# First attention of a fused decoder layer: values through 32-column tiles, part sums through DRAM, output product last

## What was changed

The values of phase 3 are computed with `cbd` as the stationary operand (32 columns) and the exponentials moving 512 columns at a time, into four 32-row tiles of one PSUM bank: 8 matmuls for 64. The result has heads and queries along the free axis. ACT copies the bank to `pvs`, four DMAs write it to a DRAM scratch, and two DMAs read it back with head and latent on the partitions (`num3`, and `den` repeated for the 4 latents). DVE inverts `den`, sums the three parts and multiplies, which gives `ctxT` with no transpose on PE. The product with `mout` stands last in PE's step, `x1` behind the cross attention's division on DVE. `x1c` and `gv` move to the next step: on ACT the first exponential stands ahead of them, on PE `p4_gv` goes behind the scores. POOL negates the mean before it computes the deviation, and takes the residual from a load of its own. The load of `q_scr` becomes 2 DMAs for 6.

```diff
-        cbd = two("cbd", [P, NPART, 2, LAT + 1], BF16)
+        cbd = two("cbd", [P, 32], BF16)
...
 # SyncE
+                def p3_out(n, u):
...
+                    sp.wait_ge(s["pvs"], done(n, u))
+                    for t in range(4):
+                        sp.dma_start(c_scr[u][8 * t:8 * t + 8].rearrange("h r q -> r h q"),
+                                     pvs[u][32 * t:32 * t + CROWS, :].rearrange("r (h q) -> r h q", h=8)).then_inc(c_out[u], 16)
+                def p3_in(n, u):
+                    sp.wait_ge(c_out[u], nth(n, 4))
...
+                    sp.dma_start(num3[:].rearrange("p k x -> p (k x)"),
+                                 c_scr[u][:, 0:CROWS - 2, :].rearrange("h (j m) q -> h j (m q)", j=LAT)).then_inc(c_in[u], 16)
+                    sp.dma_start(den[:], c_scr[u][:, CROWS - 2:CROWS, :].rearrange("h b q -> h (b q)").unsqueeze(1)
+                                 .broadcast_to([H, LAT, P])).then_inc(c_in[u], 16)
...
 # ScalarE
-                def p3_ctx(n, u):
-                    act.wait_ge(s["ctxTb"], done(n, u))
-                    nc.scalar.copy(ctxT[0:64, :], M[1][0:64, 0:P]).then_inc(s["ctx_lo"], 1)
-                    nc.scalar.copy(ctxT[64:128, :], M[2][64:128, 0:P]).then_inc(s["ctx_hi"], 1)
+                def p3_sums(n, u):
+                    act.wait_ge(s["pv0"], done(n, u))
+                    nc.scalar.copy(pvs[u][:], M[1][:]).then_inc(s["pvs"], 1)
...
+                if n[3] is not None:
+                    p3_exp(n[3], 1 - r, 1)
+                if n[4] is not None:
+                    p3_center(n[4], r)
                 if n[4] is not None:
                     p4_gv(n[4], r)
-                if n[3] is not None:
-                    p3_exp(n[3], 1 - r, 1)
                 if n[1] is not None:
                     p1_q(n[1], 1 - r)
...
+                if n[3] is not None:
+                    p3_sums(n[3], 1 - r)
                 if n[4] is not None:
                     p4_exp(n[4], r, 1)
-                if n[3] is not None:
-                    p3_ctx(n[3], 1 - r)
-                if n[4] is not None:
-                    p4_weights(n[4], r)
                 if n[0] is not None:
                     p0_xT(n[0], r)
-                if n[3] is not None:
-                    p3_center(n[3], 1 - r)
+                if n[4] is not None:
+                    p4_weights(n[4], r)
...
 # VectorE, p3_ctx
-                    dve.wait_ge(s["pv0"], done(n, u))
-                    nc.vector.tensor_reduce(pv5[:]..., M[1][:, 0:HP * NPART * 2 * (LAT + 1)]..., AX_X, ALU.add)
+                    dve.wait_ge(c_in[u], nth(n, 2))
+                    nc.vector.reciprocal(rden0[:], den[:]).then_inc(s["rden0"], 1)
+                    nc.vector.tensor_reduce(num[:], num3[:].rearrange("p k x -> p x k"), AX_X, ALU.add).then_inc(s["num"], 1)
...
+                    nc.vector.tensor_tensor(ctxT[:], num[:], rden0[:], ALU.mult).then_inc(s["ctxT"], 1)
...
-                if n[3] is not None:
-                    p3_ctx(n[3], 1 - r)
                 if n[0] is not None:
                     p0_xn(n[0], r)
...
-                if n[3] is not None:
-                    p3_x1(n[3], 1 - r)
                 if n[1] is not None:
                     p2_max(n[1], 1 - r, 1)
+                if n[3] is not None:
+                    p3_ctx(n[3], 1 - r)
+                if n[4] is not None:
+                    p4_values(n[4], r)
+                if n[3] is not None:
+                    p3_x1(n[3], 1 - r)
                 if n[4] is not None:
                     p4_x2(n[4], r)
...
 # TensorE
+                def p3_values(n, u):
...
+                    pe.wait_ge(s["p0l_1"], done(n, u))
+                    pe.wait_ge(s["p0l_0"], done(n, u))
+                    pe.wait_ge(s["p0l_pool"], done(n, u))
+                    for part in (p0h, p0l):
+                        for t in range(4):
+                            ins = mm(M[1][32 * t:32 * t + 32, :], cbd[u][:], part[:, 512 * t:512 * t + 512],
+                                     start=(part is p0h), stop=(part is p0l))
+                    ins.then_inc(s["pv0"], 1)
...
+                if n[3] is not None:
+                    p3_values(n[3], 1 - r)
                 if n[5] is not None and not ends:
                     p5_ffn(n[5], 1 - r, 2)
-                if n[3] is not None:
-                    p3_values(n[3], 1 - r, 1)
-                if n[3] is not None:
-                    p3_values(n[3], 1 - r, 0)
-                if n[5] is not None and not ends:
                     p5_ffn(n[5], 1 - r, 3)
                 if n[4] is not None:
                     p4_turn(n[4], r, 0)
-                if n[3] is not None:
-                    p3_ctxT(n[3], 1 - r)
                 if n[0] is not None:
                     p0_xT(n[0], r)
                 if n[4] is not None:
                     p4_turn(n[4], r, 1)
-                if n[3] is not None:
-                    p3_out(n[3], 1 - r)
                 if n[1] is not None:
                     p2_scores(n[1], 1 - r, 1)
                 if n[4] is not None:
                     p4_skip(n[4], r)
                 if n[4] is not None:
                     p4_values(n[4], r)
+                if n[3] is not None:
+                    p3_out(n[3], 1 - r)
```

More of the change, by code:

```diff
@@ L43 @@
 KALL = KROWS + NPART
+CROWS = 2 * (NPART * LAT + 1)
 LN_TOP = 15 * 0.6931471805599453
@@ L134, in decoder @@
         p0 = sb("p0", [P, H * S])
+        pvs = two("pvs", [P, 512])
         p0h = sb("p0h", [P, H * S], F16)
         p0l = sb("p0l", [P, H * S], F16)
-        pv5 = sb("pv5", [P, HP, 2, LAT + 1])
         lntop = sb("lntop", [P, 1])
-        rden0 = sb("rden0", [P, 2, HP])
-        ctxn = sb("ctxn", [P, 2, HP, LAT])
+        num3 = sb("num3", [P, NPART, P])
+        num = sb("num", [P, P])
+        den = sb("den", [P, P])
+        rden0 = sb("rden0", [P, P])
         ctxT = sb("ctxT", [P, P])
@@ L168, in decoder @@
         q_scr = [nc.dram_tensor(f"q_scr{u}", (2 * NPART, P, S), BF16, kind="Internal").ap() for u in range(2)]
+        c_scr = [nc.dram_tensor(f"c_scr{u}", (H, CROWS, S), F32, kind="Internal").ap() for u in range(2)]
         m_scr = [nc.dram_tensor(f"m_scr{u}", (2 * NPART * HP, P), BF16, kind="Internal").ap() for u in range(2)]
@@ L184, in decoder @@
         ld_x = [sem(f"s_xin{u}") for u in range(2)]
+        ld_r = [sem(f"s_xres{u}") for u in range(2)]
         ld_c = [sem(f"s_cin{u}") for u in range(2)]
@@ L187, in decoder @@
         q_in = [sem(f"s_qin{u}") for u in range(2)]
+        c_out = [sem(f"s_cout{u}") for u in range(2)]
+        c_in = [sem(f"s_cback{u}") for u in range(2)]
         m_out = [sem(f"s_mout{u}") for u in range(2)]
@@ L262, in p0_load, with p2_load @@
                     sp.nop(nofuse=True)
-                    sp.wait_ge(s["x0b"], done(n, u, 2))
-                    sp.nop(nofuse=True)
                     sp.dma_start(xin[u][:], x_d[bass.ds((n * 2 + u) * P, P), :]).then_inc(ld_x[u], 16)
+                def p2_load(n, u):
+                    if has(n, u, 2):
+                        sp.wait_ge(s["x1"], done(n, u, 2))
+                        sp.nop(nofuse=True)
+                    sp.dma_start(x0b[u][:], x_d[bass.ds((n * 2 + u) * P, P), :]).then_inc(ld_r[u], 16)
                 def p2_out(n, u):
@@ L283, in p1_out @@
                     if has(n, u, 2):
-                        sp.wait_ge(q_in[u], nth(n - 1, 6))
+                        sp.wait_ge(q_in[u], nth(n - 1, 2))
                         sp.nop(nofuse=True)
@@ L299, in p1_in @@
                         rows = q_scr[u][NPART * b:NPART * (b + 1)].rearrange("a (j h) q -> (a j) (h q)", j=LAT)
-                        for part in range(NPART):
-                            r0 = 64 * b + part * NPART * LAT
-                            sp.dma_start(qst[u][r0:r0 + NPART * LAT, :], rows).then_inc(q_in[u], 16)
+                        sp.dma_start(qst[u][64 * b:64 * b + KROWS, :],
+                                     rows.unsqueeze(0).broadcast_to([NPART, NPART * LAT, H * S])).then_inc(q_in[u], 16)
+                def p3_out(n, u):
+                    if has(n, u, 2):
+                        sp.wait_ge(c_in[u], nth(n - 1, 2))
+                        sp.nop(nofuse=True)
+                    sp.wait_ge(s["pvs"], done(n, u))
+                    sp.nop(nofuse=True)
+                    for t in range(4):
[3 more added lines that the diff above has]
+                    sp.wait_ge(c_out[u], nth(n, 4))
+                    sp.nop(nofuse=True)
+                    if has(n, u, 1):
+                        sp.wait_ge(s["ctxT"], done(n, u, 1))
+                        sp.nop(nofuse=True)
+                    sp.dma_start(num3[:].rearrange("p k x -> p (k x)"),
+                                 c_scr[u][:, 0:CROWS - 2, :].rearrange("h (j m) q -> h j (m q)", j=LAT)).then_inc(c_in[u], 16)
+                    sp.dma_start(den[:], c_scr[u][:, CROWS - 2:CROWS, :].rearrange("h b q -> h (b q)").unsqueeze(1)
```

(91 more changed lines are left out.)

51 lines of the change are left out of this document (19 added, 32 removed).

## The computation

```python
def _L0_attn_ref(x, Wq_d, bq_d, W_qk, b_qk, Wkv_d, bkv_d, Wv_u, bv_u, Wo, bo):
    C_q = x @ Wq_d + bq_d                       # 12 wide
    C_kv = x @ Wkv_d + bkv_d                    # 4 wide
    q = (C_q @ W_qk + b_qk).reshape(b, s, 32, 4)
    scores = einsum('bqhd,bkd->bhqk', q, C_kv) / sqrt(4)
    attn = softmax(scores, axis=-1)
    V = (C_kv @ Wv_u + bv_u).reshape(b, s, 32, 16)
    out = einsum('bhqk,bkhd->bqhd', attn, V).reshape(b, s, 512)
    return out @ Wo + bo
x = x + _L0_attn_ref(layernorm(x), ...)
x = x + _L0_xattn_ref(layernorm(x), ctx_1024, ...)
x = x + _L0_ffn_ref(layernorm(x), ...)
```

## The kernel as it stood

| | before |
|---|---|
| time, median of 3 runs | 328.81 us (326.85 to 330.98) |
| the profiled execution: time, span | 328.44 us, 326.7 us |
| PE busy | 280.2 us (86%) |
| PE weight loads | 187.8 us (57%) |
| DVE busy | 217.9 us (67%) |
| ACT busy | 181.8 us (56%) |
| POOL busy | 171.7 us (53%) |
| mean granted PE clock | 0.968 of full |
| DMA, mean of the span | 62 GB/s, 20.17 MB |

### Its profile

The page is one execution under the profiler, slowest core; times in us unless marked ns, Lnnn a source line. Parts: engine busy times, 40 slices in busy tenths (PEclk is TensorE's granted clock), DMA queues, the critical chain, the costliest instruction groups (busy, mean ns, idle before and its releaser), DMA issues.

```text
span 326.7 us, 8512 instructions
## 1 busy us (share of the span) xinstructions
PE 280.2 (86%) x2901; PEld 187.8 (57%) x2901; DVE 217.9 (67%) x404; ACT 181.8 (56%) x401; POOL 171.7 (53%) x374
## 2 busy tenths in 40 slices
PE   4597676878899999999999999999999999898785
PEld 3454454646566666566656665666566656555554
DVE  5304144458758787878787878787878786766633
ACT  2220245363838585858585848484848484937340
POOL 5303425362737575757575757575757575625122
PEclk9999599589979999999999999999999999999999
DMA  5850302110212222122222222222222212010000
GB/s 133 206 180 8 108 12 55 37 43 21 63 67 52 76 55 77 52 76 55 75 52 74 52 74 52 74 52 76 52 74 52 74 21 77 13 43 3 32 34 32
DMA packets 31404, 20.17 MB, mean 62 GB/s; under 512 B 22429, under 2 KB 24750, under 8 KB 31378
## 3 DMA queue, kind: packets, MB, share of 16 engines
q1 hardware_dynamic: 28770, 18.25, 20.1%
q10 hardware_dynamic: 2608, 1.58, 1.6%
HBM read 13.67 MB, written 6.16 MB: 61 GB/s over the span
## 4 chain that ended last, share of the span: by engine, by line
POOL 22%; PE 16%; DVE 14%; issue 14%; ACT 6%; DMA 1%; POOLq 1%; ACTq 1%; DVEq 0%; SPq 0%
POOL p0l L447 6%; PE bank L1130 4%; ACT p L609 3%; DVE st L821 3%; DVE x L819 3%; DVE pv L795 3%; POOL nmx L464 2%; PE bank L1012 2%; PE bank L1120 2%; PE bank L1203 2%; PE bank L1104 2%; PE wide L1162 2%; POOL rs L381 2%; POOL qcp L407 2%; POOL qr L403 2%
## 5 line engine op out<-in xcount | busy, mean ns | idle before, releaser
L1203 PE MATMUL bank<-weff,x2T 128*128 128x512 f32 x120 | 60.5, 622 | 0.8 <-ACT x2s L668 0.8
L785 DVE TENSOR_REDUCE mx<-wide 128x16 f32<-128x1024 f32 x32 | 39.2, 1224 | 18.4 <-PE wide L1051 18.0
L379 POOL TENSOR_TENSOR ve<-mv,epsc 128x1 f32<-128x1 f32 x32 | 6.0, 189 | 66.1 <-DVE mv L826 66.1
L609 ACT ACTIVATE p<-wide,lntop 128x1024 f32<-128x1024 f32 x32 | 35.8, 1120 | 3.3 <-PE wide L1082 3.2
L643 ACT ACTIVATE ex<-wide,nmx 128x128 f32<-128x128 f32 x128 | 34.7, 381 | 5.3 <-POOL nmx L464 5.2
L653 ACT ACTIVATE x1c<-x,nmean 128x512 f32<-128x512 f32 x16 | 11.6, 722 | 40.7 <-POOL nmean L457 40.7
L616 ACT CAST p0h<-p 128x1024 f16<-128x1024 f32 x32 | 33.5, 1048 | 0.2
L811 DVE TENSOR_TENSOR p0l<-p,p0h 128x1024 f16<-128x1024 f32 (+1 forms) x32 | 29.7, 956 | 4.3 <-ACT p0h L616 4.3
L395 POOL TENSOR_TENSOR x0b<-xin,cvec 128x512 f32<-128x512 f32 x16 | 20.5, 1280 | 13.8 <-DVE cvec L739 13.8
L1104 PEld LDWEIGHTS bank<-cbd,p0h 128*128 128x128 f16 x256 | 15.0, 96 | 22.1 <-POOL p0l L447 10.5
L1203 PEld LDWEIGHTS bank<-weff,x2T 128*128 128x128 f32 x120 | 19.7, 191 | 13.6 <-issue 12.3
(11 more groups left out here) (151 smaller groups left out, 662.2 us busy)
## 6 DMA issues: line engine op xcount, KB each, us to landing
qst<-q_scr SPq DMA_DIRECT2D x96, 48.0 KB
out_y<-y SPq DMA_DIRECT2D x15, 256.0 KB, 2.1
xin<-in_x SPq DMA_DIRECT2D x14, 256.0 KB, 2.7
q_scr<-qpart SPq DMA_DIRECT2D x16, 96.0 KB, 2.0
wo<-in_L_attn_Wo SPq DMA_DIRECT2D x1, 1024.0 KB, 6.8
fw<-in_L_ffn_W SPq DMA_DIRECT2D x1, 1024.0 KB
cin<-in_ctx ACTq DMA_DIRECT2D x16, 64.0 KB, 2.1
xin<-in_x ACTq DMA_DIRECT2D x2, 256.0 KB, 2.9
```

The lines of the kernel that those rows point to most:

```text
L609: nc.scalar.activation(p0[:, cols], W[k][:], ACT.Exp, bias=lntop[:], scale=float(LAT) ** -0.5).then_inc(s[f"e0_{k}"], 1)
L785: nc.vector.tensor_reduce(mx0[u][:, :, half], W[k][:].rearrange("p (b h c) -> p b h c", b=2, c=S), AX_X, ALU.max)\
L1203: ins = mm(M[3][:, 0:D], x2T[u][:, c, :], weff[:, c], start=(c == 0), stop=(c == DC - 1))
```

## Forecast, written ahead of the run

It took the loop from one `x1` to the next as the bound: 10.6 + 9.2 = 19.8 us a step, 3.5 more than before; times 15.5 steps is 54 us, added to 328.8 gives 383 us, range 358 to 402.

## Timing with the edit

| | before | after |
|---|---|---|
| time, median | 327.83 us (325.73 to 330.98, 4 runs) | 484.1 us (481.13 to 487.7, 4 runs) |
| ratio to before | | 1.48, 95% interval 1.4718 to 1.4882 |
| the profiled execution: time, span | 328.44 us, 326.7 us | 485.35 us, 483.5 us |
| PE busy | 280.2 us (86%) | 324.2 us (67%) |
| DVE / ACT / POOL busy | 217.9 / 181.8 / 171.7 us | 239.7 / 185.3 / 173.7 us |

A forecast was written before the change was run, and what follows sets the result against it.

The forecast's parts named there:

- no engine binds, the loop does, and it stays closed within a step: The 16.3 us step is set by the loop from one `x1` on DVE to the next, still closed within one step.
- the front of the loop: From `x1` to the end of POOL's low half: 11.97 us before, 1.4 taken off, leaving 10.6.
- the second part of the loop: From the low half's end over values, DRAM transfers, DVE work and output product to `x1`: 9.2 us for 4.34.
- 3.3 together: Writes of the sums to DRAM: four DMA issues, three at 0.38 us preceding the last, and a 2.0 us landing, with waits.
- a quicker round trip would gain little: PE's own order behind the values, linear layer through output product, takes about 8 us, nearly as long as the 9.2.
- the exponential ahead of the wait: In the front, the first exponential, 1.02 us, moves ahead of the wait; with mean before deviation, 1.4 us comes off.
- The other side: DMAs land under PE's other work, low half frees early, PE's 56 fewer matmuls save about 0.8 us a step: 317 us; faster 0.07.

## Afterwards

### Why the prediction was wrong

The forecast was slower, 383 us in a range of 358 to 402, and the kernel took 484.1.

**The main cause.** A step is one loop, from `x1` on DVE through the centring, the query split, the exponentials, their halves, the values and the output product to the next `x1`, and the change lengthened it from 16.41 to 26.16 us. Undone one after the other, the parts are: the load of `q_scr` back to six copies, 484.1 to 453.3 us; the sums kept out of DRAM, to 388.7 us; the output product and `x1` back at their old places, to 369.0 us; the rest of the order on ACT and PE, to 358.4 us; and 31 us that stay. The timeline puts these behind the low half: DVE starts 1.0 us later there, behind all 8 matmuls and the copy of the bank, its inverse, sum and product take 0.9 us more, and steps in which PE's chunks run at half the clock are 0.3 us longer; no run tried these three one by one. The kernels without the way through DRAM don't compute the attention's context and ran once each. The largest single part, and the main cause, is the way through DRAM, 65 us, and with the load that stands in its way the two are 95 of the 156 us. The shares depend on the order of undoing: the way through DRAM removed first gave 51 us, the load 44 behind it.

**Right: no engine binds, the loop does, and it stays closed within a step.** ACT and POOL are as busy as before while the time grew by half, and the 15 steps carry 146 of the 157 us of the span.

**Right in size: the front of the loop.** I gave 10.6 us from `x1` to the end of the low half, the last of the exponentials' f16 casts, on POOL; it took 10.89 on the mean of 15 steps, for 11.83 before.

**Wrong: the second part of the loop, 9.2 us predicted, 14.9 measured.** This is the step that failed, and its term for the writes to DRAM above all, "3.3 together", which measured 6.12. On the mean of 15 steps the second part took 15.27 us, so that 6.1 of the 6.4 us a step by which the forecast of 19.8 fell short lie here. By terms, in one step each:

| from the low half's end to `x1`, us | predicted | changed kernel | changed, load of `q_scr` as six copies |
|---|---|---|---|
| values, with waits | 0.7 | 0.89 | 0.89 |
| copy of the bank | 0.59 | 0.59 | 0.59 |
| waiting for SyncE's list | none | 1.09 | 1.96 |
| four writes, to the reload's issue | 3.3 | 6.12 | 3.11 |
| two reloads, to DVE's inverse | 2.4 | 3.17 | 2.92 |
| inverse, sum, product on DVE | 1.2 | 1.75 | 1.76 |
| output product, to `x1` | 1.02 | 1.29 | 2.23 |
| sum | 9.2 | 14.90 | 13.46 |

The 3.3 us were right for the writes by themselves: with the load back at six copies they took 3.11. What I left out stands in the diff: the load of `q_scr` as two copies, whose source begins with a repeat of 3, and in SyncE's list the place of the writes behind that load. I saw "2 DMAs for 6" as fewer issues and gave it no term. The trace shows it at some 3.5 busy engines and 65 GB/s, 6.8 us from issue to use, with the sums' writes landing no earlier than it. On the kernel before, the load as two copies alone costs 20 us (347.45 us, ratio 1.0582, 1.0484 to 1.0681). The rest of the gap, which the six copies leave, is the wait for SyncE's list (1.96 us, for which the sum had no term) and small excesses in the reloads, DVE's work and the product.

**Wrong: that a quicker round trip would gain little.** I held PE's own list behind the values, about 8 us, against it. With the load at six copies, leaving out the way through DRAM took the step from 24.29 to 20.29 us, 65 us in all, and issuing its writes from ACT instead of SyncE alone took 20 us off. The 8 us were near what the order alone leaves: without DRAM the second part took 9.99 us on the mean, DVE's second maximum being in it, and the kernel 388.7 us. That this lies near my 383 us is chance, since those were added up from the terms of the way through DRAM.

**Half right: the exponential ahead of the wait.** I took 1.4 us off the front, 1.02 of them because ACT's first exponential now stands ahead of its wait for `x1`'s statistics; the front became 0.94 us shorter. In the changed kernel the exponential is out of the loop, since `x1` comes last. With the product put back to its old place it sat in the loop again, and `x1c` started 4.67 us after `x1` instead of 2.91 before.

**Not in the sum: PE's clock.** Its mean grant fell from 0.968 to 0.827. In the step of the table the linear layer's chunks behind the values ran at 0.50 and took 3.22 us for 1.98. That happened in 4 of the last 14 steps, and in these the second part took 14.7 to 15.9 us, where most of the others took 15.4 to 17.6, so that it added nothing there. What the lower clock costs in the rest of the step no run here tells.

**The other side** (317 us, the DMAs hidden under PE's work) didn't come about: PE waited for the context ahead of the output product, by 1.97 us in one step of the changed kernel and 3.18 with the load as six copies.

### What to carry to other kernels

When a change puts DMAs into a loop that closes once a step, price not only their landing but also what stands ahead of them in the same issuing list and on the same DMA engines, and give every altered DMA in the diff a term of its own, above all one whose number of issues falls: look at what its outermost dimension becomes. A transfer of small tiles to DRAM and back took some 6 us by itself here (3.11 and 2.92); a place with a whole step between its write and its use would take it out of the loop, which no run here tried. And when moving a piece ahead of a wait on one engine, ask what it waits for itself: it becomes part of the loop of all that stands behind it.

### What the runs showed of the hardware that was not expected

- Two copies of 144 KB with a leading repeat of 3 move at a few engines' pace: 0.18 of the DMA engines busy at 76 GB/s where no other DMA was issued, and 6.4 to 7.2 us from the first of the two issues to use. Six copies of 48 KB took longer to issue (2.33 us for 1.5) and were in time. The Trainium skill, "DMA: Bandwidth & Descriptors", section "Why a DMA increments its semaphore by 16 and not by 1", tells how a copy's number of engines follows from its outermost dimensions; a share of 0.18, 2.9 of 16 engines, agrees with it.
- Four matmuls of 512 columns into four 32-row tiles of one bank, from 32-column weights, went side by side: the two sets of four took 0.62 us (323.53 to 324.15). In the same trace two matmuls of 512 columns of another product, one behind the other, took 0.60 us and a single one 0.39, so eight in a row would take an estimated 1.9.
- DVE's inverse of 128 columns took 0.95 us, the product of the same shape 0.29.
